# Graph attention edge blocks: the next edges split between the two relu halves, VectorE's second half behind the clamp

### What does this kernel compute?

```python
x = relu(edge_attr @ W_v2e + b_v2e)             # 100000 x 256
xV = (x @ W_V + b_V).reshape(N, H, C)           # 8 heads of 32
xK = (x @ W_K + b_K).reshape(N, H, C)
alpha = leaky_relu((xK * att_r).sum(-1), 0.2)   # one score for each edge and head
...                                             # softmax over the edges of a node
out = segment_sum(xV * w[..., None], seg)
...                                             # layernorms and two small layers on 6250 nodes
```

### Which lines change?

On ScalarE, the conversion of the edges three blocks on (relative to the block whose scores are being made) moves from behind both halves of the hidden relu to between them; its wait on `x_up` is raised by one block, since the two halves no longer both stand ahead of it. On VectorE the second half of `hidden_low` moves from ahead of `edges_low` to behind `scores`, in front of `weigh_values`. The last four blocks keep the old order.

```diff
                 def edges_high(n, u, here):
                     act.wait_ge(e_here[u], here)
-                    if not isinstance(n, int) or n:
-                        act.wait_ge(x_up, KC * n)
+                    if not isinstance(n, int) or n >= 2:
+                        act.wait_ge(x_up, KC * n + KC)
...
-                def hidden_high(n, u):
-                    act.wait_ge(va_up, n + 1)
-                    for k in range(KC):
+                def hidden_high(n, u, halves=(0, 1)):
+                    if halves[0] == 0:
+                        act.wait_ge(va_up, n + 1)
+                    for k in halves:
...
                 def made_ahead(t):
                     for u in range(R):
-                        hidden_high(R * t + (u + 1), (u + 1) % R)
+                        hidden_high(R * t + (u + 1), (u + 1) % R, (0,))
                         edges_high(R * t + (u + 3), (u + 3) % R, 16 * t + (16 if u < 1 else 32))
+                        hidden_high(R * t + (u + 1), (u + 1) % R, (1,))
                         row_ends(t, u)
                         weights(t, u)
...
-                def hidden_low(n, u):
-                    for k in range(KC):
+                def hidden_low(n, u, halves=(0, 1)):
+                    for k in halves:
...
                 def made_behind(t, first):
                     for u in range(R):
-                        hidden_low(R * t + (u + 1), (u + 1) % R)
+                        hidden_low(R * t + (u + 1), (u + 1) % R, (0,))
                         edges_low(R * t + (u + 3), (u + 3) % R)
                         scores(t, u, first and u == 0)
+                        hidden_low(R * t + (u + 1), (u + 1) % R, (1,))
                         weigh_values(t, u)
```

### What does the profiler show before the change?

One profiled execution on the slowest core, in us unless ns is written; L12 is line 12 of the kernel. 1 busy time (PEld: TensorE's weight loads), 2 busy tenths in 40 slices (PEclk: granted clock), 3 DMA queues, 4 the chain that ended last, 5 costly groups with the idle time before them and its releaser, 6 DMA issues.

```text
span 1789.9 us, 32051 instructions
## 1 busy us (share of the span) xinstructions
PE 1732.3 (97%) x10054; PEld 1461.9 (82%) x10055; DVE 1424.2 (80%) x2864; ACT 1013.3 (57%) x1981; POOL 881.8 (49%) x800
## 2 busy tenths in 40 slices
PE   7999999999999999999999999998799999999985
PEld 5578888888888888888888888887678788878863
DVE  8978778787878787877778777874588999988982
ACT  1256666666666666666666666664344555454452
POOL 0037777777777777777777777775000000000000
PEclk9999999999999999999999999999899999999996
DMA  4446777777777775655555555553898888887831
GB/s 130 165 142 233 234 234 227 229 235 233 222 233 234 228 244 189 192 187 182 190 191 185 183 192 191 182 198 133 339 332 300 313 296 299 299 302 279 299 121 47
DMA packets 129684, 395.77 MB, mean 221 GB/s; under 512 B 21334, under 2 KB 54864, under 8 KB 129632
## 3 DMA queue, kind: packets, MB, share of 16 engines
q1 hardware_dynamic: 84959, 278.93, 48.1%
q0 software_dynamic: 37632, 109.25, 16.1%
q10 hardware_dynamic: 7040, 6.93, 1.1%
HBM read 247.95 MB, written 147.46 MB: 221 GB/s over the span
## 4 chain that ended last, share of the span: by engine, by line
PE 92%; DVE 4%; issue 1%; ACT 1%; DMA 1%; SPq 0%; ACTq 0%; DVEq 0%
PE ps L805 33%; PE ps L793 31%; PE ps L882 10%; PE ps L905 6%; PE ps L879 3%; PE ps L880 3%; PE ps L906 2%; PE ps L731 2%; PE ps L896 1%; PE ps L739 1%; PE ps L749 1%; PE ps L750 1%; PE ps L871 1%; DVE lows L1268 1%; DVE late L1131 1%
## 5 line engine op out<-in xcount | busy, mean ns | idle before, releaser
L515 POOL DMA_INDIRECT binned_rows<-late,at x784 | 877.9, 1120 | 361.3 <-issue 194.4
L805 PEld LDWEIGHTS ps<-w_va,lows 128*128 128x128 f32 x4704 | 586.8, 189 | 45.6 <-DVE late L1176 41.1
L805 PE MATMUL ps<-w_va,lows 128*128 128x264 f32 x4704 | 613.2, 286 | 2.0 <-DVE late L1176 2.0
L793 PE MATMUL ps<-lows,w_in 128*128 128x512 f32 x2352 | 580.5, 394 | 1.2 <-issue 1.2
L793 PEld LDWEIGHTS ps<-lows,w_in 128*128 128x128 f32 x2352 | 427.2, 187 | 91.6 <-issue 1.4
L1122 DVE TENSOR_TENSOR lows<-ps,lows 128x512 fp32r<-128x512 f32 x392 | 269.4, 687 | 91.3 <-ACT ps L572 89.5
L1176 DVE TENSOR_TENSOR late<-ps,late 128x512 f32<-128x512 f32 x392 | 252.5, 687 | 70.6 <-ACT late L585 70.6
L1116 DVE TENSOR_TENSOR lows<-early,lows 128x1024 fp32r<-128x1024 f32 x196 | 240.1, 1225 | 55.1 <-ACT lows L562 54.8
L585 ACT ACTIVATE late<-kept,minus_base 128x32 f32<-128x32 f32 x196 | 63.5, 324 | 386.1 <-DVE kept L1165 386.1
L570 ACT ACTIVATE lows<-ps,cols 128x512 fp32r<-128x512 f32 x392 | 267.2, 682 | 9.6 <-PE ps L793 4.2
L572 ACT ACTIVATE ps<-ps,cols 128x512 f32<-128x512 f32 x392 | 257.0, 656 | 0.0
(11 more groups left out here) (147 smaller groups left out, 1286.3 us busy)
## 6 DMA issues: line engine op xcount, KB each, us to landing
early<-binned_rows SPq DMA_DIRECT2D x147, 819.0 KB, 6.6
early<-in_edge_attr SPq DMA_DIRECT2D x196, 512.0 KB, 4.0
binned_rows<-late SPq DMA_DIRECT2D x49, 477.8 KB
binned_rows<-late,at POOLq DMA_INDIRECT x784
late<-in_x_cols SPq DMA_DIRECT2D x49, 128.0 KB, 2.5
x_update<-late SPq DMA_DIRECT2D x49, 128.0 KB, 2.5
late<-in_x SPq DMA_DIRECT2D x11, 512.0 KB, 8.2
late<-x_update SPq DMA_DIRECT2D x11, 512.0 KB, 9.1
```

Source lines behind the costliest of these rows:

```text
L515: pool.indirect_dma_start(rows, bass.IndirectOffsetOnAxis(ap=at[:, u, j:j + 1], axis=0), row[:, u, j, :], None, bounds_check=bound, oob_is ...
L793: last = pe.matmul(ps[:, 2 * u + m, :], w_in[b][:, k, m * P:(m + 1) * P], e_t[a][:, u, k, :], start=(k == 0 and a + b == 0), stop=(k == KC ...
L805: last = pe.matmul(ps[:, 4 + j, 0:VA], x_t[a][:, u, k, j * P:(j + 1) * P], w_va[b][:, k, :], start=(k == 0 and a + b == 0), stop=(k == KC ...
```

### How long did it take before?

| | us |
|---|---|
| median of three runs (lowest to highest) | 1790.91 (1790.49 to 1792.9) |
| the profiled execution | 1791.81 |
| its span | 1789.9 |
| TensorE (PE) busy | 1732.3 (97%) |
| VectorE (DVE) busy | 1424.2 (80%) |
| ScalarE (ACT) busy | 1013.3 (57%) |
| GpSimd (POOL) busy | 881.8 (49%) |
| from 700 to 1100 us, inside the edge blocks: PE, DVE, ACT, POOL busy | 400.00, 319.29, 263.99, 311.83 |
| scatters of GpSimd in those 400 us | 277 |

### What was predicted before the run?

The prediction took TensorE to set the pace in the edge blocks, with a 0.21 us wait of the values' loads per block. Cutting it to 0.045 would gain 0.165 x 196 = 32 us from 1791, giving 1759 us, range 1750 to 1778.

### Did it help?

New time over old: 0.991, so faster.

| | before | after |
|---|---|---|
| median of six runs each, us | 1792.66 | 1776.26 |
| lowest to highest, us | 1790.49 to 1795.1 | 1774.85 to 1778.3 |
| the profiled execution, us | 1791.81 | 1775.37 |
| its span, us | 1789.9 | 1773.5 |

The ratio is 0.991, with a 95% interval from 0.9898 to 0.9923: faster by 16.4 us, about half of the 32 us that were forecast. They bound the edge blocks.

What follows compares the result with a forecast made beforehand.

Steps and rivals of the forecast that it cites:

- what held the scores back: Edge blocks, VectorE: the edges' low part, late behind ScalarE's high part, delays the scores; they would begin 0.59 us earlier.
- the second half on VectorE: Moved half between clamp and weighing: about 0.65 us less 0.39 us of waiting, 0.26 us net; weighing about 0.33 us earlier.
- the price of the wait: Edge blocks, TensorE: the values' weight loads wait 41.1 us in all, and that total is all the change can win.
- the wait nearly closes: Values' loads in edge blocks: 0.045 us left of a 0.21 us wait, a gain of 0.165 x 196 = 32 us.
- TensorE sets the pace: Edge blocks: TensorE is the pacing engine but waits once a block, 0.21 us for each of 196 blocks.
- GpSimd's scatters: Rival: GpSimd's queue, 277 scatters in 400 us, may set the period; time unchanged at 1791 us, within 0.2% with 0.07.
- The raised wait of the edges: Rival: edges stay as late, scores do not move, 0.26 us paid per block, 51 us, 1842 us; slower with 0.05.

### Why was the prediction right in direction and forecast twice the gain?

The forecast was 1759 us with a range of 1750 to 1778; 1776.3 us were measured, inside the range but near its end, with a gain of 16.4 us where 32 were forecast.

**The main cause.** Before, the edge blocks ran at the pace of a loop through ScalarE and VectorE: exponential, four relu passes, high part of the edges, low part, scores, exponential. Its steps follow one another almost without slack (about 0.02 us a block is a wait for TensorE), and a turn takes 5.784 us on average. With the change TensorE's own cadence sets the period: 12 hidden matmuls at 0.233 us and 24 values matmuls at 0.121 us, 5.707 us, while ScalarE and VectorE wait for TensorE in every block. The difference, 0.078 us x 196 blocks = 15.3 us, is nearly all of the 16.4 us measured. Over half of it comes from one block in four, in which a single step of ScalarE (exponential to first relu pass) took 0.41 us instead of 0.23; it stands where ScalarE's program loop goes back to its start, which no run tried as its cause. Two runs show the two limits: with one values matmul left out the changed kernel took 1752.0 us, 24.3 us less, so TensorE binds after the change; and with ScalarE's new order alone, which lengthens the loop to 6.331 us, the kernel took 1896.5 us.

**Right: what held the scores back.** The prediction named the low part of the edges, behind a high part that stood behind four relu passes. After the change the scores wait for TensorE's values instead (122.5 us in all), and the second half on VectorE fits between clamp and weighing. Against TensorE's hidden stage the scores came 0.46 us earlier on average, where 0.59 was forecast, and the weighing 0.28 us earlier (1.83 us after its first load, 2.12 before), where 0.33 was forecast. In the block from which the forecast was read, one of the late ones, these are 0.63 and 0.46. The wait of the values' loads vanished, where 0.045 us a block was to be left.

**Wrong: the price of the wait.** This step failed: "the wait nearly closes ... a gain of 0.165 x 196 = 32 us" counted each microsecond for which the weight loads stood idle as one that the kernel would win. The loads waited 0.21 us a block before, but a block was only 0.078 us longer than TensorE's own cadence. The end of the hidden loads had been taken for the end of TensorE's hidden work. In fact loads run ahead of matmuls: after the change the first values load starts at 709.33 and its matmul at 709.56. Sorted by the gap between the last hidden load and the first values load, blocks before with a mean gap of 0.178 us took 5.731 us, and those with 0.379 us took 5.930, against 5.707 without a wait: about the first 0.16 us of the gap is nearly free, and the rest is paid in full. Two more kernels agree: with VectorE's new order alone the 71 blocks with a gap over 0.3 us (mean 0.357) cost 0.195 each, and with ScalarE's alone a mean gap of 0.782 cost 0.622. So most blocks of before had little to win, and the prediction, which took the wait's total, could not see that.

The Trainium skill, page "TensorE: Matmul & The Clock Gate", section "Architectural detail: the array is 16× 32×32, not 1× 128×128", says that TensorE's queue can pull weight loads ahead of matmuls in flight; the trace agrees (0.23 us between first values load and matmul after the change, 0.01 and 0.09 in the two blocks shown of before, whose loads came late).

**Wrong: "TensorE sets the pace".** Before, it followed. The prediction did name the loop, as "slightly longer than TensorE's own work", but did not size it: that difference, 5.784 less 5.707 us, was what the change could win. With VectorE's new order alone the loads waited longer, 52.2 us in all, and the time grew by only 4.2 us (1798.2 against 1794.0 beside it), because the loop through ScalarE and VectorE stayed as it was but for 0.034 us more of waiting for TensorE. With ScalarE's new order alone that loop grew to 6.331 us and the kernel took 1896.5 us. The gain needs both halves: ScalarE must make the high part early, and VectorE must not put the second relu half in front of using it.

**The rivals.** GpSimd's scatters, busy or at issue nearly all the time, do not set the period: they followed to 5.587 us a block when TensorE had one matmul less to do. The raised wait of the edges costs ScalarE 22.9 us in 140 blocks, 0.16 us each, with room to spare: VectorE is done with the edges before the values end, and then stands idle about 0.6 us.

### What carries over to other kernels?

When a wait is to be removed, first look for the loop that sets the period: the chain of steps across engines in which each step begins as the one before ends. That its start-to-start distances add up to the period is true of every chain that closes on itself; the mark of the one that sets the pace is that it holds no slack. The gain is the distance to the next longest loop or engine, not the length of the wait seen. Look at single blocks and not at means alone: here one block in four held more than half of what could be won. On TensorE the distance is read from the starts of the matmuls over a whole block, since weight loads run ahead and a short wait of theirs costs little. Two reorderings on two engines may each be worthless or harmful alone and gain together.

### What did the runs show of the hardware that was not expected?

At a granted clock of 1.00 (2.4 GHz) the matmuls of this kernel, loads included, kept a pitch of 0.233 us for 512 columns and 0.121 us for 264, steady over all of the stretch looked at: about 2.2 columns per nanosecond in both shapes. What sets that pace was not tried. A full TensorE row (400.00 us busy of 400) was seen both with 0.078 us a block lost and with none. The Trainium skill, page "Perfetto Trace Analysis", section "Identifying the Most-Contended Engine", says that the matmul busy share is not a good measure of how close a kernel comes to the most that TensorE could do, and this pair of traces agrees.

The price of a late weight load had two parts in these kernels: up to a gap of about 0.16 us next to nothing (5.707 to 5.731 us a block), and one for one beyond (gaps of 0.379, 0.357 and 0.782 us cost 0.223, 0.195 and 0.622). Part of it shows only behind the first late matmul: at a gap of 0.219 us the way from hidden to values was still 2.797 us, and that from values to the next hidden 2.970 instead of 2.907.

VectorE's clamp of 128x32 took a mean of 0.478 us before and 0.317 us after, and GpSimd has one stretched scatter in each block in both (a mean of 1.64 us before and 1.56 us after, where the others take 0.97). In the kernel with less TensorE work the stretched one was shorter still, 1.43 us. The records show when it happens: each of the 137 stretched scatters before and the 149 after from 300 to 1150 us started while VectorE's low part of the edges was running, and was longer than the others by what was left of that operation less about 0.13 us. The clamp took 0.48 us in the 142 blocks of before in which it ran inside a scatter, 0.30 us in the other 5, and after the change it never ran wholly inside one. No run separated the two engines, so the reason stays open.
